# Turning two more blocks of own rows on the core, inside earlier blocks

### Which function is being tuned?

```python
# x: 4096 x 128, adj: 4096 x 4096, evals: 4096, all float32
coefs = exp(-evals * max(t, 1e-8))[:, None]
x_spec = adj.T @ x                  # first product
y = adj @ (coefs * x_spec)          # second product
out = layernorm(x + y, axis=-1)
```

### What does the change do?

The own rows of blocks 6 and 5 now come early: 6's after three loads of block 1, 5's after three loads of block 2. They are multiplied at that point (into the two y banks), turned there one tile per chunk in four chunks in a row, alternately in the bank `yt_ps` and in bank 0 of `turn_ps`, and parked aside; the aside buffer grows from three places to five. The turned rows of block 6 no longer come from HBM; 7's and 8's still do, behind all loads. Blocks 7 and 8 sum in banks 1 and 2 of `turn_ps`. The scratch for dynamic DMA is cut, which makes room in SBUF.

```diff
--- before.py
+++ after.py
@@ -39,7 +39,7 @@
 STARTS = [sum(WIDTHS[:b]) for b in range(BLOCKS)]
 LOADS = N * N // (P * LOAD)
 RAW = 8
-ASIDE = 3
+ASIDE = 5
 SPLIT = 6
 AHEAD = 4
 XG = 8
@@ -65,17 +65,27 @@
 EARLY = [1, 2, 3, 4]
-PARKED = [2, 3, 4]
-GIVEN = [6, 7, LAST]
-AT_END = [LAST - 1, LAST]
-ASIDE_OF = {2: 0, 3: 1, 4: 2, 6: 0, 7: 1, LAST: 0}
-ASIDE_BEFORE = {6: 2, 7: 3, LAST: 6}
+MIDWAY = [6, 5]
+WITHIN = {6: 1, 5: 2}
+PARKED = [2, 3, 4] + MIDWAY
+GIVEN = [7, LAST]
+ASIDE_OF = {2: 0, 3: 1, 4: 2, 6: 3, 5: 4, 7: 0, LAST: 1}
+ASIDE_BEFORE = {7: 2, LAST: 3}
+Y_BANK = {0: ("y", 0), 1: ("y", 1), 2: ("turn", 1), 3: ("turn", 2), 4: ("turn", 3), 6: ("y", 0), 5: ("y", 1),
+          7: ("turn", 1), LAST: ("turn", 2)}
+Y_AFTER = {6: 0, 5: 1, 7: 2, LAST: 3}
+MIDWAY_AT = [FIRST_LOAD[WITHIN[_b]] + 3 for _b in MIDWAY]
 X_PIECES = [(0, 4), (4, 20), (20, 32)]
@@ -85,6 +95,9 @@
 RING = [("adj", 0)] + [("adj", own_load(b)) for b in EARLY[:3]] + [("x", 1), ("adj", own_load(EARLY[3])), ("adj", 1)]
 RING += [("x", 2), ("adj", 2), ("adj", 3)]
 RING += [("adj", load) for load in range(FIRST_LOAD[1], LOADS) if ("adj", load) not in RING]
+for _b, _load in zip(MIDWAY, MIDWAY_AT):
+    RING.remove(("adj", own_load(_b)))
+    RING.insert(RING.index(("adj", _load)), ("adj", own_load(_b)))
 HALVED = [0, own_load(EARLY[0])]
@@ -109,6 +122,11 @@
     return max(b for b in range(BLOCKS) if FIRST_KT[b] <= kt)
+TURN_ORDER = [_kt for _b in [0] + EARLY + MIDWAY for _kt in range(FIRST_KT[_b], FIRST_KT[_b + 1])]
+PARK_ORDER = [_kt for _kt in TURN_ORDER if block_of_kt(_kt) in PARKED]
 def block_of_chunk(c):
     return block_of_load(CHUNK_TABLE[c][0])
@@ -174,11 +192,12 @@
         own = CHUNKS_OF[own_load(b)][0]
         for j in range(tiles):
             kt = FIRST_KT[b] + j
-            if b > max(EARLY) and b not in GIVEN:
-                add("turn", own + 2 + j, kt)
-            if b > max(EARLY) or b in PARKED:
-                at_end = CHUNKS - AHEAD + (kt - FIRST_KT[AT_END[0]]) // 2
-                add("evict", at_end if b in AT_END else END[b - 1] + 13 + j, kt)
+            if b in MIDWAY:
+                add("turn", own + 1 + j, kt)
+                add("park", own - 1 + j, kt)
+            if b in PARKED or b in GIVEN:
+                at_end = CHUNKS - AHEAD + (kt - FIRST_KT[GIVEN[0]]) // 2
+                add("evict", at_end if b in GIVEN else END[b - 1] + 13 + j, kt)
         if b == LAST:
             continue
@@ -312,9 +331,7 @@
         def turn_bank(kt):
-            if block_of_kt(kt) > max(EARLY):
-                return turn_ps[:, kt % OT]
-            return yt_ps[:] if kt % 2 == 1 else turn_ps[:, 0]
+            return yt_ps[:] if TURN_ORDER.index(kt) % 2 == 1 else turn_ps[:, 0]
         def turned_tile(kt):
             b = block_of_kt(kt)
@@ -322,13 +339,14 @@
         def parked_there(sequencer, kt):
-            n = kt - FIRST_KT[PARKED[0]] + 1
+            n = PARK_ORDER.index(kt) + 1
             sequencer.wait_ge(parked_by_act, (n + 1) // 2)
             if n >= 2:
                 sequencer.wait_ge(parked_by_dve, n // 2)
         def y_bank(b):
-            return turn_ps[:, b - 1, :WIDTHS[b]] if b in PARKED else y_ps[:, b % 2, :WIDTHS[b]]
+            banks, at = Y_BANK[b]
+            return (y_ps if banks == "y" else turn_ps)[:, at, :WIDTHS[b]]
         def split_chunk(parts, c):
             return parts[:, SPLITS.index(c) % SPLIT, :CHUNK_TABLE[c][2]]
@@ -400,7 +418,7 @@
                         sp.wait_ge(a_lo_ready, SPLITS.index(c) + 1)
                 b = block_of_load(number)
                 if number == own_load(b) and b not in GIVEN:
-                    sp.wait_ge(turned, FIRST_KT[b + 1])
+                    sp.wait_ge(turned, TURN_ORDER.index(FIRST_KT[b + 1] - 1) + 1)
             for at, (what, number) in enumerate(RING):
                 if at >= RAW:
@@ -417,10 +435,7 @@
                 size = LOAD // 4 if number == LOADS - 1 else LOAD // 2 if number in HALVED else LOAD
                 for start in range(0, LOAD, size):
                     send(number, start, size)
-                b = block_of_load(number)
-                if b in GIVEN and b not in AT_END and number == own_load(b):
-                    load_turned(b)
-            for b in AT_END:
+            for b in GIVEN:
                 load_turned(b)
             sp.wait_ge(rows_ready_dve, OT // 2)
@@ -460,14 +475,14 @@
                 elif block_of_kt(kt) in PARKED:
                     parked_there(act, kt)
                 else:
-                    act.wait_ge(turned, kt + 1)
+                    act.wait_ge(turned, TURN_ORDER.index(kt) + 1)
                 if kt >= TURNED:
                     act.wait_ge(second_done, kt - TURNED + 1)
                 act.activation(at_hi[:, kt % TURNED], turned_tile(kt), ACT.Copy).then_inc(at_hi_ready, 1)
             def park(kt):
-                act.wait_ge(turned, kt + 1)
+                act.wait_ge(turned, TURN_ORDER.index(kt) + 1)
                 act.activation(set_aside(kt), turn_bank(kt), ACT.Copy).then_inc(parked_by_act, 1)
             def copy_y(b):
@@ -499,7 +514,7 @@
                         split_high(h)
                 for c in BESIDE_SPLIT[h]:
                     for kt in beside["park"].get(c, []):
-                        if (kt - FIRST_KT[PARKED[0]]) % 2 == 0:
+                        if PARK_ORDER.index(kt) % 2 == 0:
                             park(kt)
                     for kt in beside["evict"].get(c, []):
                         evict_high(kt)
@@ -546,7 +561,7 @@
                                   ALU.subtract).then_inc(at_lo_ready, 1)
             def park(kt):
-                dve.wait_ge(turned, kt + 1)
+                dve.wait_ge(turned, TURN_ORDER.index(kt) + 1)
                 dve.tensor_copy(set_aside(kt), turn_bank(kt)).then_inc(parked_by_dve, 1)
             def scale_y(b):
@@ -579,7 +594,7 @@
                         split_low(h)
                 for c in BESIDE_SPLIT[h]:
                     for kt in beside["park"].get(c, []):
-                        if (kt - FIRST_KT[PARKED[0]]) % 2 == 1:
+                        if PARK_ORDER.index(kt) % 2 == 1:
                             park(kt)
                     for kt in beside["evict"].get(c, []):
                         evict_low(kt)
@@ -630,9 +645,9 @@
                 pe.wait_ge(a_hi_ready, SPLITS.index(c) + 1)
                 if b == 0:
                     pe.wait_ge(x_lo_ready, x_group(c) + 1)
-                if c == BEGIN[b] and b > max(EARLY):
-                    pe.wait_ge(y_copied, max(a for a in range(b) if a not in PARKED and a % 2 == b % 2) + 1)
+                if c == BEGIN[b] and b in Y_AFTER:
+                    pe.wait_ge(y_copied, Y_AFTER[b] + 1)
                 for i, (n, columns) in enumerate(tiles):
                     pe.matmul(y, x_hi[:, n], hi[:, columns], start=c == BEGIN[b] and i == 0, stop=False)
                     pe.matmul(y, x_lo[:, n], hi[:, columns], start=False, stop=False)
@@ -657,13 +672,11 @@
                 if j == 0 and b <= max(EARLY):
                     pe.wait_ge(*loaded(own_load(b), 0 if b == 0 else LOAD // 2))
-                if b > max(EARLY) + 1:
-                    pe.wait_ge(at_lo_ready, kt - OT + 1)
-                elif b > max(EARLY):
-                    pe.wait_ge(y_copied, max(EARLY) + 1)
-                    parked_there(pe, FIRST_KT[b] - 1)
+                if b in MIDWAY:
+                    if TURN_ORDER.index(kt) % 2 == 1:
+                        pe.wait_ge(s_scaled, WITHIN[b])
+                    parked_there(pe, TURN_ORDER[TURN_ORDER.index(kt) - 2])
                 elif kt >= 2 and block_of_kt(kt - 2) in PARKED:
                     parked_there(pe, kt - 2)
                 elif kt >= 2:
@@ -682,6 +695,10 @@
                 else:
                     pe.wait_ge(s_scaled, b)
+                for a in MIDWAY:
+                    if WITHIN[a] == b:
+                        parked_there(pe, FIRST_KT[a + 1] - 1)
                 for j in range(WIDTHS[b] // P):
                     last = pe.transpose(yt_ps[:, j * C:(j + 1) * C], y_sb[:, j * P:(j + 1) * P], ident[:])
                 last.then_inc(y_transposed, 1)
@@ -733,7 +750,7 @@
 def build_program():
-    nc = bass.Bass("TRN2", target_bir_lowering=False, num_devices=CORES)
+    nc = bass.Bass("TRN2", target_bir_lowering=False, num_devices=CORES, dynamic_dma_scratch_size=1024)
     def dram(name, shape, kind):
         return nc.dram_tensor(name, shape, F32, kind=kind).ap()
```

### Where does the old version spend its time?

How to read it: one execution, slowest core, us unless ns; L and a number is a source line. 1 busy time by engine, 2 the same in 40 slices (tenths; PEclk the granted TensorE clock), 3 DMA queues, 4 the chain that set the end, 5 groups by cost and what they waited for, 6 DMA issues and landing times.

```text
span 237.0 us, 3815 instructions; the slowest of 8 cores (233.9 to 237.0 us)
## 1 busy us (share of the span) xinstructions
PE 225.5 (95%) x1091; PEld 180.9 (76%) x1091; DVE 185.0 (78%) x205; ACT 160.9 (68%) x200; POOL 0.7 (0%) x6
## 2 busy tenths in 40 slices
PE   7898999999999999999999999999999999999981
PEld 5565998767777688888888888888868877789950
DVE  0257799878587988987999799789947898879924
ACT  2148699676576859777966797669645895868722
POOL 1000000000000000000000000000000000000000
PEclk9999999999999999999999999999999999999998
DMA  5999999999999999999999999999999999998001
GB/s 146 310 303 343 332 344 336 348 339 339 342 340 346 335 339 317 330 339 344 337 347 332 328 348 344 337 335 336 317 346 330 324 342 346 340 309 283 14 0 46
DMA packets 11395, 72.35 MB, mean 305 GB/s; under 512 B 1520, under 2 KB 1776, under 8 KB 3184
## 3 DMA queue, kind: packets, MB, share of 16 engines
q1 hardware_dynamic: 10944, 71.96, 90.6%
q10 hardware_dynamic: 432, 0.15, 0.2%
HBM read 71.84 MB, written 0.26 MB: 304 GB/s over the span
## 4 chain that ended last, share of the span: by engine, by line
DMA 55%; PE 25%; DVE 7%; ACT 6%; issue 4%; SPq 1%; DVEq 0%; ACTq 0%
DMA raw<-adj 55%; PE y_ps L641 6%; PE y_ps L638 5%; PE y_ps L637 5%; DVE a_lo L540 5%; ACT a_hi L455 4%; PE o_ps L693 1%; PE o_ps L694 1%; PE o_ps L697 1%; ACT x_hi L446 1%; SPq L387 1%; PE yt_ps L673 1%; PE turn_ps L673 1%; PE yt_ps L686 1%; PE turn_ps L637 0%
## 5 line engine op out<-in xcount | busy, mean ns | idle before, releaser
L540 DVE TENSOR_TENSOR a_lo<-raw,a_hi 128x1024 fp32r<-128x1024 f32 (+1 forms) x125 | 146.4, 1204 | 31.2 <-ACT a_hi L455 29.9
L455 ACT ACTIVATE a_hi<-raw 128x1024 fp32r<-128x1024 f32 (+1 forms) x125 | 125.1, 1039 | 45.6 <-DMA raw<-adj 41.4
L637 PE MATMUL y_ps<-a_hi,x_hi 128*128 128x512 f32 (+1 forms) x184 | 64.3, 360 | 0.3 <-ACT a_hi L455 0.3
L638 PE MATMUL y_ps<-a_hi,x_lo 128*128 128x512 f32 (+1 forms) x184 | 63.5, 355 | 0.0
L641 PE MATMUL y_ps<-a_lo,x_hi 128*128 128x512 f32 (+1 forms) x184 | 49.2, 360 | 1.3 <-DVE a_lo L540 1.0
L637 PEld LDWEIGHTS y_ps<-a_hi,x_hi 128*128 128x128 f32 x184 | 34.7, 189 | 6.3 <-issue 1.3
L638 PEld LDWEIGHTS y_ps<-a_hi,x_lo 128*128 128x128 f32 x184 | 34.8, 189 | 4.7
L641 PEld LDWEIGHTS y_ps<-a_lo,x_hi 128*128 128x128 f32 x184 | 30.8, 189 | 9.5 <-issue 5.2
L637 PE MATMUL turn_ps<-a_hi,x_hi 128*128 128x512 f32 x92 | 36.7, 399 | 0.2 <-ACT a_hi L455 0.2
L638 PE MATMUL turn_ps<-a_hi,x_lo 128*128 128x512 f32 x92 | 35.9, 390 | 0.0
L641 PE MATMUL turn_ps<-a_lo,x_hi 128*128 128x512 f32 x92 | 28.9, 395 | 0.5 <-DVE a_lo L540 0.3
(11 more groups left out here) (55 smaller groups left out, 124.0 us busy)
## 6 DMA issues: line engine op xcount, KB each, us to landing
raw<-adj SPq DMA_DIRECT2D x61, 1024.0 KB, 21.0
raw<-adj SPq DMA_DIRECT2D x4, 512.0 KB, 7.5
aside<-adj_turned SPq DMA_DIRECT2D x2, 1024.0 KB, 16.5
raw<-x SPq DMA_DIRECT2D x1, 1024.0 KB, 16.1
raw<-adj SPq DMA_DIRECT2D x4, 256.0 KB, 18.2
raw<-x SPq DMA_DIRECT2D x1, 768.0 KB, 23.6
aside<-adj_turned SPq DMA_DIRECT2D x1, 512.0 KB, 20.0
ys_sb<-x SPq DMA_DIRECT2D x1, 256.0 KB, 5.3
```

The lines of the kernel that those rows point to most:

```text
L455: act.activation(split_chunk(a_hi, c), raw_chunk(c), ACT.Copy).then_inc(a_hi_ready, 1)
L540: dve.tensor_tensor(split_chunk(a_lo, c), raw_chunk(c), split_chunk(a_hi, c).bitcast(F32), ALU.subtract).then_inc(a_lo_ready, 1)
L637: pe.matmul(y, x_hi[:, n], hi[:, columns], start=c == BEGIN[b] and i == 0, stop=False)
L638: pe.matmul(y, x_lo[:, n], hi[:, columns], start=False, stop=False)
```

### What were the times without the change?

| | before |
|---|---|
| time, median of 3 | 237.36 us (236.95 to 239.21) |
| the profiled execution: its time, its span | 238.54 us, 237.0 us |
| spans of the 8 cores | 233.9 to 237.0 us |
| TensorE, VectorE, ScalarE busy | 95%, 78%, 68% |
| moved by DMA | 72.35 MB, mean 305 GB/s |
| chain that ended last | DMA 55%, TensorE 25%, VectorE 7%, ScalarE 6% |

### What was expected?

It took adjacency transfers to bound the kernel until about 177 us, then nearly TensorE. Saving one transfer gives 3.1 us, less 1.0 us TensorE can't follow: 2.1 us, so 237.4 becomes 235.3 us, range 233.2 to 237.6.

### Did it help?

Change in run time: -0.6%.

| | before | changed |
|---|---|---|
| time, median of 20 | 237.31 us (236.18 to 239.21) | 235.93 us (235.18 to 237.16) |
| ratio | | 0.994, 95% interval 0.9923 to 0.9957 |
| spans of the 8 cores, profiled execution | 233.9 to 237.0 us | 232.4 to 233.8 us |
| moved by DMA | 72.35 MB | 71.30 MB |
| TensorE instructions on the page | 1,091 | 1,107 |

The account below looks back on a forecast made before the run.

Parts of the forecast that it names:

- the saved transfer: Block 6's turned rows, 1,024 KB, first issued at 157.5 us: not sending them was to save 3.1 us at some 338 GB/s.
- Until about 177 us the end hangs on the transfers: Adjacency loads were said to fill the queue at 329 to 341 GB/s, a 512 KB chunk every 1.55 us, before TensorE nearly closes.
- its last gap, from 200.4 to 203.23 us: Near the end of the products: back-to-back matmuls were said to break once, about 1 us, behind a load.
- Every load comes 3.1 us sooner, TensorE can't follow by 1.0 us: Loads behind block 6's turned rows: 3.1 us sooner, less 1.0 us TensorE can't make up, a gain of 2.1 us.
- TensorE's 22.2 us against 21.7 us of transfers in each 14-chunk stretch: Over three 14-chunk stretches TensorE was to fall 1.5 us behind the transfers, some 1 us of it not made up.
- The turns added early count nothing: Early copies and turns: 16 transposes, 1.8 us of TensorE, and eight copies were counted as free while transfers close.
- The way to slower: Split loops: turns' waits for the spectrum's bank and parking copies break the load queue twice, 2 us each: 239.4 us; chance 0.08.

### Why the prediction came out as it did

The forecast was 235.3 us from 237.4, a gain of 2.1; measured were 235.93 from 237.31, a gain of 1.4. The direction held, and so did the saved transfer as the main cause; the gain forecast was half as large again as the measured one. That it came so near has luck in it: the saving alone brought much less than forecast, and a part of the difference may have been made up by the new order of TensorE's work, which wasn't in the sum. The stated range, 233.2 to 237.6 us, also held no gain at all.

**The main cause of the gain is the transfer that isn't sent.** With that 1,024 KB transfer put back into the changed kernel at its old place in the stream, and nothing else moved, the kernel took 237.83 us, 1.0018 of the kernel before (0.9988 to 1.0048), against 0.994 (0.9923 to 0.9957) for the change. The saving acts on the cores whose loads run late: in the profiled execution with the transfer back, the chain of work that ended last goes on six of eight cores through a load that landed at 171 us or later; without the transfer, on none behind 73 us.

**"Until about 177 us the end hangs on the transfers"** was read off the slowest core of one execution, and this step failed for the other cores. It was true of two cores of eight, whose chains (of the work that ended last) go through loads landing at 174 and 184 us. On five others the last load in the chain landed at 75 to 98 us and TensorE was closed, that is back to back for the rest, from 102 to 103 us on; on one it was from 68 us on. By these chains, what comes sooner behind 157 us is worth nothing to them. Cutting the transfer alone, in the old order, took the late cores away and left the others: 236.27 us against 236.92 us, ratio 0.9963 (0.9935 to 0.9991), not the forecast 2.1 us. Even the slowest core's chain was read wrongly in one place: its last gap, from 200.4 to 203.23 us, was put down to a load and stands behind a place in the split buffer that TensorE gave back; TensorE itself was busy for 2.6 us of these 2.8.

**"Every load comes 3.1 us sooner, TensorE can't follow by 1.0 us"** named the right loss and set it too small: this is the term that was mis-sized. Of 3.1 us of transfer saved, the transfer cut alone brought 0.65 us by the medians and 0.9 us by the ratio, so the loss is 2.2 to 2.5 us. I had summed it from the moment of the saving on, as TensorE's 22.2 us against 21.7 us of transfers in each 14-chunk stretch, and had taken 1.0 of the 1.5 us so found, for which I gave no reason. In fact TensorE was closed long before on six of eight cores, and after the change it is closed from some 40 us on in six of eight cores. With 12 matmuls of 0.227 us left out behind 134 us, the changed kernel took 234.45 us, and the median span over all cores and runs fell by 2.6 us for 2.7 us of work.

**"The turns added early count nothing"** was right for the time. With 24 of their 32 transposes left out, 2.6 us of TensorE, the changed kernel took 235.78 us, ratio 0.9942 (0.9916 to 0.9969) against 0.994. The median span over all cores and runs shrank by 0.85 us.

**Not in the sum at all was where block 5's turn had stood.** It was priced as work that only changes places. In the old order it ran at 150 to 156 us, where TensorE is closed on most cores. With the transfer cut in the old order, leaving out 12 of its 16 transposes as well took the ratio from 0.9963 to 0.9898 (0.9876 to 0.992), 1.5 us. So that turn was on the path there. Moving it gives back less than leaving it out: the whole change is at 0.994, some 0.5 us below the transfer cut alone, and the intervals of these two (0.9923 to 0.9957 and 0.9935 to 0.9991) overlap. What the new order adds is therefore likely but not settled. Alone it is worth nothing: with block 5's rows moved early and the transfer kept, the kernel took 237.47 us, ratio 1.0009 (0.9977 to 1.0041), and the slowest core of its profiled execution had a load landing at 174 us. Side by side: transfer cut alone 0.9963, new order alone 1.0018 (both blocks) or 1.0009 (one), together 0.994.

**The way to slower**, waits of the turns for the spectrum's bank and the parking copies, didn't come about (its price, 235.3 us and two breaks of 2 us, is also 239.3 us and not the stated 239.4): on core 0 of the changed kernel the DMA engines were busy throughout from 60 to 100 us, TensorE waits for the parking copies of VectorE 1.2 us in two times and for those of ScalarE 0.3 us in one, and the row of the first reads

```profile
PE yt_ps L686 <- DVE aside L565: 1.2, 2, 0.8
```

What stays open: why the new order with the transfer kept has six cores with late loads where the old order has two, in one execution of each. A likely reason is that blocks end two to four chunks later in it, so that more second products stand behind a late load. No run changed that alone. Nor did any run change alone another thing that the new order does: in the old one the queue of loads stands for 10 to 12 us, until 156 to 157 us, for block 5's turn. With the transfer cut, the eight cores moved 323 GB/s on average from 155 to 165 us behind that wait, against 339 with the whole change.

### What carries over to other kernels?

Where the metric is the slowest of several cores, read the chain of all cores before costing a change: the slowest one may be the only one bound by what its chain shows, and a saving there ends where the next core's limit begins. Where two resources are both within a few per cent of full, expect that savings don't simply add: here less traffic alone gave 0.4%, better placed TensorE work alone nothing, and both together 0.6%, though the step from 0.4 to 0.6% lies within the intervals. Price a move of work by what the engine does at both places, even if the sum of the work stays the same.

### What did the runs show of the hardware?

Which core is slowest changes from run to run: in the 20 runs of the changed kernel cores 0 to 6 were each the slowest at least once. The late cores can hardly be told by their rate. In the execution before, the windows of core 0, then those of core 2, from 100 to 175 us:

```profile
100.00:175.00 75.00, 74.83 (x343) 61.34 (x342) 66.86 (x67) 56.74 (x66) 0.00 (x0) 1.00 1.00 339
```

```profile
100.00:175.00 75.00, 75.00 (x345) 61.83 (x344) 64.75 (x66) 54.28 (x64) 0.00 (x0) 1.00 1.00 337
```

A rate of 337 instead of 339 GB/s is 0.6%, and over 75 us that makes 0.4 us of lateness; the spans of these two cores differ by 3.1 us. Where the rest comes from isn't shown; that the late core also meets the knot of ScalarE and VectorE work late, with no time left to make it up, is a guess. The Trainium skill, HBM Reference, Specifications (TRN2), gives an effective 358 GB/s for each of the two cores that share a stack; the 337 to 339 GB/s of these windows, at a DMA share of 1.00, lie 5 to 6% below it.
